# Small-matrix products split into quarters, new static orders on all engines, and filler products late in TensorE's order

### What does this kernel compute?

```python
def _L0_conv_ref(x, w_phi, w_theta, w_g, w_mask):
    phi = einsum('oc,bchw->bohw', w_phi, x).reshape(b, c, n)
    theta = transpose(einsum(..., w_theta, x).reshape(b, c, n), (0, 2, 1))
    g = transpose(einsum(..., w_g, x).reshape(b, c, n), (0, 2, 1))
    attn = softmax(theta @ phi, axis=1)
    y = transpose(attn @ g, (0, 2, 1)).reshape(b, inter, h, w)
    return einsum('oc,bchw->bohw', w_mask, y) + x

def _L1_attn_ref(x, qkv_w, proj_w, proj_b):      # N=256 tokens, 8 heads of 16
    q, k, v = split((x @ qkv_w.T).reshape(B, N, 3, H, D))
    scores = einsum('bhnd,bhmd->bhnm', q, k) * D ** -0.5
    out = 0
    for ws in (9, 17):
        attn = softmax(where(dist <= ws // 2, scores, -inf))
        out = out + einsum('bhnm,bhmd->bhnd', attn, v)
    return (out / 2).transpose(...).reshape(B, N, C) @ proj_w.T + proj_b

def _L1_ffn_ref(x, kernel, bias, ...):
    return qdq_e4m3(x) @ qdq_e4m3(kernel) + bf16(bias)

x = _L0_conv_ref(x, ...)
t = _to_tokens(x)
t = t + _L1_attn_ref(_ln_t(t), ...)
t = t + _L1_ffn_ref(_ln_t(t), ...)
```

### What does the change do?

The 128 small products of the scores and of the value product are each issued in four parts of 32, and other steps of TensorE's order may stand between the parts; the semaphore waits stand ahead of part 0 and the signal behind part 3. The orders of all four compute engines are replaced. From scores(7, 0) on, TensorE's order holds 63 filler products of the constant rows (128x256, bf16), written to an unused half of bank 1. No arithmetic of the result changes. The orders of ScalarE, VectorE and GpSimd are cut here.

```diff
@@ -28,6 +28,7 @@
 WIDE = 2 * RADIUS[0] + 1
 NARROW = 2 * RADIUS[1] + 1
 WINDOWS = TOK // QW
+PART = WINDOWS // 4
 PADDED = PAD + TOK + PAD
 QUAD = 2 * D
 BAND = QW * WIDE
@@ -152,7 +153,7 @@
 
         bank = [ctx.enter_context(nc.psum_tensor(f"bank{i}", [128, 512], F32)) for i in range(8)]
         ps_u, ps_attn = bank[0][:, 0:TOK], bank[0][:, TOK:TOK + HALF]
-        ps_gt = [bank[1][:, 0:TOK], bank[5][:, 0:TOK]]
+        ps_gt, ps_spare = [bank[1][:, 0:TOK], bank[5][:, 0:TOK]], bank[1][:, TOK:2 * TOK]
         ps_zt, ps_v = bank[2][:, TOK:2 * TOK], bank[2][:, PAD:PAD + TOK]
         ps_q, ps_k = bank[3][:, 0:TOK], bank[3][:, TOK:2 * TOK]
         ps_pv, ps_proj = bank[6][:, :], bank[6][:, 0:TOK]
@@ -224,13 +225,15 @@
         def _(pe):
             mm = nc.tensor.matmul
 
-            def keep_warm(at, count):
+            def keep_warm(count):
+
                 for _ in range(count):
-                    mm(bank[at][:, 0:TOK], warm_rows[:, 0:C], warm_rows[:, :], start=True, stop=True)
+                    mm(ps_spare, warm_rows[:, 0:C], warm_rows[:, :], start=True, stop=True)
 
             def begin_warm(count):
                 pe.wait_ge(warm_made, 1)
-                keep_warm(7, count)
+                for _ in range(count):
+                    mm(bank[7][:, 0:TOK], warm_rows[:, 0:C], warm_rows[:, :], start=True, stop=True)
 
             def fold_bilinear():
                 pe.wait_ge(bilinear_in, 32)
@@ -302,32 +305,36 @@
                 mm(ps_k, qkv_t[:, 1, :], zt_sb[:, u, :], start=True, stop=True)
                 mm(ps_q, qkv_t[:, 0, :], zt_sb[:, u, :], start=True, stop=True).then_inc(kq_mm, 1)
 
-            def scores(u):
-                if u == 0:
-                    pe.wait_ge(edges_made, 1)
-                wait(pe, turned_done, u)
-                mm(bank[4][:, :].rearrange("p (w n) -> p w n", w=WINDOWS)[:, 0:WINDOWS:WINDOWS - 1, :],
-                   edge_rows[:, :, :].rearrange("p i k -> p (i k)"), edge_cols[:, :, :], start=True, stop=False)
-                pe.wait_ge(qk_done, u + 1)
-                for w in range(WINDOWS):
+            def scores(u, part):
+                if part == 0:
+                    if u == 0:
+                        pe.wait_ge(edges_made, 1)
+                    wait(pe, turned_done, u)
+                    mm(bank[4][:, :].rearrange("p (w n) -> p w n", w=WINDOWS)[:, 0:WINDOWS:WINDOWS - 1, :],
+                       edge_rows[:, :, :].rearrange("p i k -> p (i k)"), edge_cols[:, :, :], start=True, stop=False)
+                    pe.wait_ge(qk_done, u + 1)
+                for w in range(part * PART, part * PART + PART):
                     for i in range(PAIRS):
                         q = slice(QUAD * i, QUAD * (i + 1))
                         last = mm(bank[4][q, w * QUAD:(w + 1) * QUAD],
                                   k_pad[q, u % SLOTS, w * QW:w * QW + KW],
                                   q_two[q, u % SLOTS, w, :, :].rearrange("p e q -> p (e q)"),
                                   start=False, stop=(w == WINDOWS - 1))
-                last.then_inc(scores_mm, 1)
-
-            def weigh_values(u):
-                wait(pe, t2_done, u)
-                pe.wait_ge(probt_done, u + 1)
-                for w in range(WINDOWS):
+                if part == 3:
+                    last.then_inc(scores_mm, 1)
+
+            def weigh_values(u, part):
+                if part == 0:
+                    wait(pe, t2_done, u)
+                    pe.wait_ge(probt_done, u + 1)
+                for w in range(part * PART, part * PART + PART):
                     at = w * QUAD
                     for i in range(PAIRS):
                         q = slice(QUAD * i, QUAD * (i + 1))
                         last = mm(ps_pv[q, at:at + QUAD], v_win[q, u % SLOTS, w, :],
                                   prob_t[q, u % SLOTS, at:at + QUAD], start=True, stop=True)
-                last.then_inc(pv_mm, 1)
+                if part == 3:
+                    last.then_inc(pv_mm, 1)
 
             def project(u):
                 pe.wait_ge(att_done, u + 1)
@@ -365,11 +372,11 @@
             fold_g_weights()
             column_attention(0)
             project_g(0)
-            project_g(1)
             turn_weights()
             apply_bilinear(1)
             mix_tokens(0)
             column_attention(1)
+            project_g(1)
             apply_bilinear(2)
             mix_tokens(1)
             turn_z(0)
@@ -377,95 +384,154 @@
             project_g(2)
             project_v(0)
             project_kq(0)
+            mix_tokens(2)
             apply_bilinear(3)
-            mix_tokens(2)
+            turn_z(1)
+            scores(0, 0)
+            column_attention(3)
+            scores(0, 1)
+            scores(0, 2)
+            scores(0, 3)
+            project_v(1)
+            apply_bilinear(4)
+            project_kq(1)
             project_g(3)
-            turn_z(1)
-            column_attention(3)
-            scores(0)
-            apply_bilinear(4)
-            project_v(1)
-            project_kq(1)
+            column_attention(4)
+            scores(1, 0)
+            turn_z(2)
+            scores(1, 1)
+            scores(1, 2)
+            project_v(2)
+            scores(1, 3)
+            apply_bilinear(5)
+            project_kq(2)
+            column_attention(5)
             mix_tokens(3)
-            column_attention(4)
+            weigh_values(0, 0)
+            weigh_values(0, 1)
+            weigh_values(0, 2)
+            weigh_values(0, 3)
             project_g(4)
-            turn_z(2)
-            scores(1)
-            apply_bilinear(5)
-            project_v(2)
+            scores(2, 0)
+            scores(2, 1)
             mix_tokens(4)
-            project_kq(2)
-            weigh_values(0)
-            column_attention(5)
-            scores(2)
+            project(0)
             apply_bilinear(6)
-            project_g(5)
             turn_z(3)
-            project(0)
-            column_attention(6)
+            scores(2, 2)
+            scores(2, 3)
             project_v(3)
             project_kq(3)
+            weigh_values(1, 0)
+            weigh_values(1, 1)
+            project_g(5)
+            weigh_values(1, 2)
+            weigh_values(1, 3)
+            column_attention(6)
+            scores(3, 0)
+            turn_t2(0)
             mix_tokens(5)
-            turn_t2(0)
-            weigh_values(1)
-            scores(3)
-            project_g(6)
             project(1)
+            apply_bilinear(7)
+            scores(3, 1)
             turn_z(4)
-            turn_z2(0)
-            apply_bilinear(7)
-            mix_tokens(6)
+            scores(3, 2)
+            scores(3, 3)
             project_v(4)
             project_kq(4)
-            weigh_values(2)
+            turn_z2(0)
+            weigh_values(2, 0)
+            weigh_values(2, 1)
+            weigh_values(2, 2)
+            weigh_values(2, 3)
+            feed_forward(0)
             column_attention(7)
-            scores(4)
+            project_g(6)
+            turn_t2(1)
+            scores(4, 0)
+            project(2)
+            turn_z2(1)
+            scores(4, 1)
+            turn_z(5)
+            scores(4, 2)
+            scores(4, 3)
+            project_v(5)
+            weigh_values(3, 0)
+            feed_forward(1)
+            mix_tokens(6)
+            weigh_values(3, 1)
+            project_kq(5)
+            weigh_values(3, 2)
             project_g(7)
-            turn_z(5)
-            project(2)
-            feed_forward(0)
-            project_v(5)
-            project_kq(5)
-            weigh_values(3)
+            weigh_values(3, 3)
+            scores(5, 0)
+            turn_t2(2)
+            scores(5, 1)
             mix_tokens(7)
-            turn_t2(1)
-            scores(5)
             turn_z(6)
-            turn_z2(1)
             project(3)
+            scores(5, 2)
+            scores(5, 3)
             project_v(6)
+            turn_z2(2)
             project_kq(6)
-            feed_forward(1)
-            weigh_values(4)
-            turn_t2(2)
-            scores(6)
+            weigh_values(4, 0)
+            weigh_values(4, 1)
+            weigh_values(4, 2)
+            weigh_values(4, 3)
+            feed_forward(2)
+            scores(6, 0)
+            scores(6, 1)
+            scores(6, 2)
             turn_z(7)
-            turn_z2(2)
             project(4)
+            turn_t2(3)
+            scores(6, 3)
             project_v(7)
             project_kq(7)
-            feed_forward(2)
-            turn_t2(3)
-            scores(7)
+            weigh_values(5, 0)
             turn_z2(3)
-            weigh_values(5)
+            weigh_values(5, 1)
+            weigh_values(5, 2)
+            weigh_values(5, 3)
+            scores(7, 0)
+            keep_warm(1)
             feed_forward(3)
+            keep_warm(2)
+            project(5)
             turn_t2(4)
-            project(5)
```

(220 more changed lines are left out.)

59 lines of the change are left out of this document (13 added, 46 removed).

### What does the profiler show before the change?

How to read it: one execution, slowest core, us unless ns; L and a number is a source line. 1 busy time by engine, 2 the same in 40 slices (tenths; PEclk the granted TensorE clock), 3 DMA queues, 4 the chain that set the end, 5 groups by cost and what they waited for, 6 DMA issues and landing times.

```text
span 105.6 us, 5282 instructions
## 1 busy us (share of the span) xinstructions
PE 81.7 (77%) x2341; PEld 64.5 (61%) x2341; DVE 68.8 (65%) x249; ACT 48.8 (46%) x134; POOL 41.2 (39%) x86
## 2 busy tenths in 40 slices
PE   5997899997959993999699429949766896964360
PEld 3575589786748983997588428748553574831110
DVE  1015699989993497299499707567994869637121
ACT  1544874582441377156147304655834444244420
POOL 5000262609255177148238303353948193020300
PEclk9999999999995799589999985999996555588555
DMA  1775100000000000000001000010100101010101
GB/s 27 200 164 145 61 0 6 3 6 6 0 6 6 3 0 6 6 0 9 6 0 53 9 0 6 14 45 6 50 6 6 50 6 50 6 50 0 50 0 50
DMA packets 3974, 2.95 MB, mean 28 GB/s; under 512 B 944, under 2 KB 3952, under 8 KB 3952
## 3 DMA queue, kind: packets, MB, share of 16 engines
q1 hardware_dynamic: 3728, 2.56, 8.5%
q10 hardware_dynamic: 224, 0.07, 0.3%
HBM read 1.57 MB, written 1.05 MB: 25 GB/s over the span
## 4 chain that ended last, share of the span: by engine, by line
PE 70%; issue 12%; DVE 10%; ACT 6%
PE bank L328 11%; PE bank L315 10%; PE bank L261 5%; PE bank L275 5%; PE bank L266 4%; PE bank L302 3%; PE bank L283 3%; PE bank L298 3%; PE bank L343 3%; PE bank L349 3%; ACT z_sb L541 3%; PE bank L303 3%; DVE out_all L808 3%; PE bank L336 3%; PE bank L229 3%
## 5 line engine op out<-in xcount | busy, mean ns | idle before, releaser
L315 PE MATMUL bank<-q_two,k_pad 32*32 32x32 f32 x1024 | 11.9, 196 | 7.6 <-issue 7.6
L315 PEld LDWEIGHTS bank<-q_two,k_pad 32*32 32x32 f32 x1024 | 10.4, 107 | 8.6 <-issue 8.3
L1014 POOL TENSOR_TENSOR rstd<-ve,minus_half 128x2 f32<-128x2 f32 x8 | 5.6, 699 | 21.3 <-DVE ve L729 21.3
L328 PEld LDWEIGHTS bank<-prob_t,v_win 32*32 32x32 f32 x1024 | 11.1, 118 | 4.1 <-issue 3.1
L328 PE MATMUL bank<-prob_t,v_win 32*32 32x32 f32 x1024 | 12.3, 206 | 1.6 <-issue 1.3
L1033 POOL TENSOR_TENSOR diff<-turned,row_max 128x272 f32<-128x272 f32 x8 | 5.3, 658 | 14.0 <-DVE row_max L752 14.0
L1026 POOL TENSOR_TENSOR rstd<-ve,minus_half 128x2 f32<-128x2 f32 x8 | 5.6, 696 | 12.1 <-DVE lift L796 12.1
L747 DVE STREAM_TRANSPOSE turned<-bank 128x512 f32<-128x512 f32 x8 | 5.6, 704 | 5.1 <-PE bank L315 5.1
L800 DVE TENSOR_SCALAR y_tiny<-bank 128x256 f32<-128x256 f32 x8 | 3.4, 419 | 8.3 <-PE bank L349 8.3
L768 DVE STREAM_TRANSPOSE prob_t<-prob 128x512 f32<-128x512 f32 x8 | 8.4, 1054 | 0.0
L514 ACT COPY zt_sb<-bank 128x256 f32<-128x256 f32 x8 | 3.0, 372 | 11.1 <-PE bank L291 11.1
(11 more groups left out here) (120 smaller groups left out, 210.7 us busy)
## 6 DMA issues: line engine op xcount, KB each, us to landing
x_all<-in_x_dram SPq DMA_DIRECT2D x8, 128.0 KB, 2.9
out_dram<-out_all SPq DMA_DIRECT2D x8, 128.0 KB, 1.7
qkv_rows<-in_L_attn_qkv_w_dram SPq DMA_DIRECT2D x1, 192.0 KB, 2.9
proj_rows<-in_L_attn_proj_w_dram SPq DMA_DIRECT2D x1, 64.0 KB, 3.0
proj_bias<-in_L_attn_proj_b_dram SPq DMA_DIRECT2D x1, 64.0 KB, 3.7
ffn_k<-in_L_ffn_kernel_dram SPq DMA_DIRECT2D x1, 64.0 KB, 3.1
theta_w<-in_L_conv_w_theta_dram SPq DMA_DIRECT2D x1, 32.0 KB, 2.0
phi_w<-in_L_conv_w_phi_dram ACTq DMA_DIRECT2D x1, 32.0 KB, 2.3
```

Source lines behind the costliest of these rows:

```text
L315: last = mm(bank[4][q, w * QUAD:(w + 1) * QUAD], k_pad[q, u % SLOTS, w * QW:w * QW + KW], q_two[q, u % SLOTS, w, :, :].rearrange("p e q -> ...
L328: last = mm(ps_pv[q, at:at + QUAD], v_win[q, u % SLOTS, w, :], prob_t[q, u % SLOTS, at:at + QUAD], start=True, stop=True)
L1014: p.tensor_tensor(rstd1[:, u, :], ve1[:, u, :], minus_half[:, :], ALU.pow).then_inc(rstd1_done, 1)
```

### How fast was the old version?

| | before |
|---|---|
| time, median of 3 runs | 109.03 us (105.21 to 111.29) |
| the profiled execution | 107.36 us, span 105.6 us |
| mean granted TensorE clock | 0.845 of full speed |
| busy | PE 81.7 us (77%), PEld 64.5, DVE 68.8 (65%), ACT 48.8, POOL 41.2 |
| chain that ended last | PE 70%, issue 12%, DVE 10%, ACT 6% |
| instructions of PE | 2341 products and 2341 weight loads |
| instruction queue q8 | 18 packets, 0.29 MB |

### What was expected?

The prediction took TensorE to bound the kernel up to about 80 us, then units going one after another at half clock. Its sum: 109.0 - 3.5 (stops) - 1.5 (value products) - 0.5 (fillers, clock) = 103.5 us, range 99.5 to 108.5 us.

### Faster or slower?

Faster: a run takes 7.3% less time than it did.

| | before | after |
|---|---|---|
| time, median | 107.8 us (105.21 to 111.29, 4 runs) | 98.45 us (97.52 to 99.07, 4 runs) |
| ratio | | 0.927, 95% interval 0.905 to 0.948 |
| profiled execution, span | 107.36 us, 105.6 us | 97.97 us, 96.2 us |
| PE busy | 81.7 us | 85.1 us, 8.9 of them fillers |
| PE waits put down to "issue" | 10.9 us | 3.4 us |

Some executions of every kernel here are disturbed and up to 8 us longer; ratios are of the others, called clean runs, and where few of them are left the text gives their times.

A forecast was written before the change was run, and what follows sets the result against it.

The forecast's parts named there:

- PE's stops with operands ready are the instruction stream running dry: Inside the runs of 128 small score products TensorE stands still 7.6 us in six stops, read as instructions running out.
- The size of that term: Quarter runs between long products were to remove half to two thirds of 7.6 us of score stops, about 4.5 us.
- removing stops gives the time back less 1 us: Of about 4.5 us of stops removed, about 1 us is lost to waits of the new order: 3.5 us less.
- The tail, 2 us less: From 80 us on: 1.5 us less from splitting value products ahead of feed-forward products, 0.5 us net from fillers and clock.
- fillers nearly fit at full clock: 63 fillers, 14 us or half that at full clock, nearly fit PE's 7.5 us of feed-forward waits; net 0.5 us less.
- the rival in which the clock stays at half: Tail stays at half clock, fillers overrun waits by 6.5 us; with one more fetch stop 111 us; slower by over 2%: 0.10.

### Why the prediction had the direction right and its terms wrong

The forecast was 103.5 us, 5.1% under the 109.03 us it started from, with a range of 99.5 to 108.5 us. The median measured is 98.45 us, 1 us below that range; the ratio of clean runs, 0.927, on 109.03 us is 101.1 us, inside it. That this ratio falls inside the range is in part luck: the range was wide, and the terms missed on both sides (below). The main cause of the gain is the split and the new orders together. Neither does it alone: new orders with whole runs and no fillers took 110.34 us, a split in the old orders 110.18 us, the kernel before 108.6 to 108.7 us beside them, and both together, without fillers, 100.01 us (98.45 us with them). Two things stay open. The order was changed on TensorE, ScalarE, VectorE and GpSimd at once, so which of the new orders are needed is not shown; and the split in the old orders had its parts at other places than the changed kernel.

- **That PE's stops with operands ready are the instruction stream running dry: right.** Every gap longer than 0.55 us put down to "issue" in the traces before and after lies at the same place of a block of 256 PE instructions, and 64 more instructions at the start moved the breaks in three runs of scores from 109, 91 and 60 products to 77, 59 and 28.
- **The size of that term: too small.** The forecast took half to two thirds of the 7.6 us of stops inside the scores, 4.5 us, off. It had left out the stops that the profile put at other lines (2.0 us at a transpose, 1.3 us at the value product); the whole was 10.9 us, and 3.4 us are left: 7.5 us less.
- **That removing stops gives the time back less 1 us: the step that failed.** It is not how this kernel works. With the split alone in the old orders 6.3 us of stops went and the time did not fall, because PE's waits for the other engines grew from 10.2 to about 16 us. Every step in PE's order also sets when ScalarE and VectorE get their input, and PE gets it back from them. I had priced the new orders as a loss of 1 us; they are what let the stops' time be kept. Without fillers, split and new orders together had 2.5 us of stops and 10.8 us of waits for other engines (in the one trace, of a run of 101.5 us), against 10.9 and 10.2 us before; the new orders with whole runs had 7.0 and 17.1 us (in the one trace, of a run of 111.03 us). The 4.0 us of waits in the changed kernel are so few because fillers stand in them. With the runs put back together where their first parts stood, orders and fillers kept, the time rose to 108.87 us although stops rose by only 4.0 us: PE stood 3.2 us until ScalarE had copied a transposed result. With the scores put together where their last parts stood, and the values where their first parts stood, it rose to 109.42 us with 1.3 us more stops. The split's second use, small pieces with which PE fills the time of such a copy (0.37 us of ScalarE) without holding back the scores, had no term in the sum.
- **The tail, 2 us less: too much.** The forecast took 1.5 us off for splitting the value products and 0.5 us for fillers and clock. From the transpose of the normalised values of unit 4 to the end the kernel before took 21.7 us and the changed one 20.8 us, 0.9 us less, although the clock there is full instead of mostly half. The last four residual transposes follow each other after 5.9, 5.9 and 4.7 us before and after 5.6, 5.9 and 4.5 us in the changed kernel. The tail is a chain in which VectorE and ScalarE have a large part, and their pieces have the same length as before. Of the last unit's chain before:

```profile
98.40 0.70 PE bank L343 x2
99.10 0.02 issue
99.13 0.47 ACT t2b L549
99.60 0.77 ACT z_sb L541 x2
100.37 0.04 issue
100.42 0.70 PE bank L349 x2
```

 and after:

```profile
89.73 0.45 PE bank L350 x2
90.18 0.02 issue
90.20 0.47 ACT t2b L615
90.68 0.77 ACT z_sb L607 x2
91.45 0.05 issue
91.50 0.45 PE bank L356 x2
91.95 0.02 issue
91.97 0.44 DVE y_tiny L866
92.41 0.02 issue
92.43 0.42 ACT y_tiny L620
```

 The transposes take 0.45 us where they took 0.70 us at half clock; ScalarE's 0.47 and 0.77 us are unchanged.
- **That fillers nearly fit at full clock, and the rival in which the clock stays at half: the first was right.** They cost 0.14 us each, 8.9 us in all, forecast 14 us or half of it; the clock was full from 69.3 us to the end of the span. But what they gain is small: in clean runs the changed kernel without them took 97.66 and 98.53 us, with them 97.52 to 98.94 us. In the kernel before, 53 of them went with 104.8 us against 108.73 us, with an interval of the ratio (0.940 to 1.023) that leaves this open.

How the clock shares in the gain can't be fully told apart. Before, four of its five half-clock stretches, all but the last, begin close to long stops. TensorE's windows before (from, to, length, busy of PE, weight loads, VectorE, ScalarE, GpSimd, then the clock) show three of them, behind stops that end at 31.88 and 41.99 us and between the stops that end at 59.65 and 62.94 us:

```profile
32.00:35.40 3.40, 3.40 (x48) 3.16 (x44) 0.72 (x1) 0.73 (x3) 1.45 (x3) 0.50 0.03 5
42.30:45.60 3.30, 3.30 (x66) 3.24 (x54) 1.19 (x3) 0.59 (x2) 0.33 (x1) 0.50 0.02 5
62.80:66.10 3.30, 3.16 (x12) 2.87 (x12) 2.05 (x9) 1.09 (x3) 0.94 (x2) 0.50 0.02 5
```

The fourth, the long one from 79.8 to 93.4 us, begins at the end of a stop:

```profile
79.75 0.85 PE L328 MATMUL bank<-prob_t,v_win 32*32 32x32 f32 x44 [1.06 <-issue]
```

After, the one such stretch (from 62.5 us) follows a stop of 1.53 us, and a wait of 0.93 us lies inside it:

```profile
59.26 1.10 PE L334 MATMUL bank<-prob_t,v_win 32*32 32x32 f32 x106
61.89 0.38 PE L334 MATMUL bank<-prob_t,v_win 32*32 32x32 f32 x22 [1.53 <-issue]
...
63.85 1.38 PE L319 MATMUL bank<-q_two,k_pad 32*32 32x32 f32 x86 [0.93 <-ACT q_two L588]
```

The Trainium skill, "TensorE: Matmul & The Clock Gate", Part 1, says that a monitor of PE's recent activity sets the clock; these rows agree. What the clock saves in work is not shown: PE's busy time without the fillers' was 76.2 us (85.1 - 8.9) against 81.7 us before, but 83.2 us in the trace of the changed kernel without fillers, although that was at half clock for 21.3 us and the kernel before for 32.7 us. And a fuller clock without the rest brings little: with whole runs and fillers in the new orders only 6.8 us were at half clock and the kernel took 108.87 us.

### What carries over to other kernels?

Where a profile says "issue" in a long stream of tiny products, number the engine's instructions: gaps whose numbers are equal modulo 256 point to a stream that is used up faster than it is fetched. Long steps between the small ones took them away here (from 10.9 to 4.6 us even in the old orders). But sum the stops over all lines, and don't book them as a gain before you have asked what the other engines get later by the new places: here 6.3 us of stops removed brought nothing in the old orders, and 7.5 us removed came with the whole gain in the new ones. Reading one engine's idle time by its cause, stops and waits apart, before and after, shows which of the two happened; fillers hide such waits from that count, so read it in a kernel without them.

### What did the runs show of the hardware that was not expected?

- In the traces before and after, a stop of PE with its operands ready, longer than 0.55 us, comes only at one of every 256 instructions and ends 2.2 to 3.0 us after a 16,384-byte packet of the instruction queue begins. Blocks that PE used up in 1.2 to 3.06 us were followed by gaps of 1.07 to 2.09 us, the first block, of 3.97 us, by one of 0.79 us.
- With 32 tiny products at the very start, 64 instructions, every later stop lay elsewhere in the work, and "issue" was 13.5 us instead of 10.9 us, in one trace of each.
- The granted clock that the profile shows is 1.00 both over the first 10 us and from 90 us on. Yet twelve constant products took 2.74 us at the start, and ten of the same products took 1.25 us near the end, so the clock of the rows does not show this slow start:

```profile
1.25 2.74 PE L236 MATMUL bank<-warm_rows 128*128 128x256 bf16 x12 [1.25 <-DVE warm_rows L722]
90.00 1.25 PE L231 MATMUL bank<-warm_rows 128*128 128x256 bf16 x10
```
